# Softmax sums in a decoder's cross-attention: GpSimd adds four key blocks in place of two before TensorE sums them

### What does this kernel compute?

```python
qh, kh, vh = proj(q, W_q, b_q), proj(k, W_k, b_k), proj(v, W_v, b_v)     # 16 heads of 32
scores = jnp.einsum('bhqd,bhkd->bhqk', qh, kh) / jnp.sqrt(jnp.float32(D_K))
scores = jnp.where(m == 0, jnp.float32(NEG_INF), scores)
attn = jax.nn.softmax(scores, axis=-1)                                   # over 1024 keys
context = jnp.einsum('bhqk,bhkd->bhqd', attn, vh)
return context.transpose(0, 2, 1, 3).reshape(B, S, D_MODEL) @ W_o.T + b_o
```

### What does the change do?

GpSimd still adds blocks in pairs, now pair 0 of a quad into slot 0 of `pt_pair` and pair 1 into slot 1, and then adds both slots into slot 1. TensorE sums slot 1 once for four blocks, at the end of the loop's block 2 and block 6 of a half. The last quad has no such addition: TensorE sums both slots. VectorE's copy of the sums moves from block 2 to block 3 and the four reciprocals from blocks 3 to 6 to blocks 4 to 7.

```diff
--- before.py
+++ after.py
@@ -1129,7 +1129,7 @@
     LEAD = 6
     PARTS = 4
     STACKS = 2
-    PAIRS = KB // 2
+    QUADS = KB // 4
     assert UNITS == 2 * KB and NB == 1
 
     masked = -1e9 / SCALE
@@ -1169,7 +1169,7 @@
         mask_rows = sem("mask_rows")
         s_mm = sem("s_mm")
         exp_set = sem("exp_set")
-        pv_mm, pair_set, sum_mm = sem("pv_mm"), sem("pair_set"), sem("sum_mm")
+        pv_mm, pair_set, quad_set, sum_mm = (sem(n) for n in ("pv_mm", "pair_set", "quad_set", "sum_mm"))
         c_mm, c_max = sem("c_mm"), sem("c_max")
         hi_set, parts_set = sem("hi_set"), sem("parts_set")
         mt_mm, mt_evac = sem("mt_mm"), sem("mt_evac")
@@ -1267,11 +1267,16 @@
 
             def pair_sums(g, i):
 
-                n = PAIRS * g + i // 2
+                n = KB // 2 * g + i // 2
+                quad = n // 2
                 pool.wait_ge(exp_set, HT * (KB * g + i) + HT)
-                wait(pool, sum_mm, n - 1)
+                wait(pool, sum_mm if n % 2 else quad_set, quad)
                 pool.tensor_tensor(pt_pair[:, n % 2, :, :], pt[:, (i - 1) % 4, :, :], pt[:, i % 4, :, :], ALU.add
                                    ).then_inc(pair_set, 1)
+                if n % 2 and quad < QUADS * NHALF - 1:
+                    pool.wait_ge(pair_set, n + 1)
+                    pool.tensor_tensor(pt_pair[:, 1, :, :], pt_pair[:, 0, :, :], pt_pair[:, 1, :, :], ALU.add
+                                       ).then_inc(quad_set, 1)
 
             def normalised(g):
                 half = g % 2
@@ -1311,7 +1316,7 @@
                 dve.tensor_copy(max_t[:, :], ps_max[0][0:2 * UNITS, 0, 0:P]).then_inc(mt_evac, 1)
 
             def summed(g):
-                dve.wait_ge(sum_mm, PAIRS * (g + 1))
+                dve.wait_ge(sum_mm, QUADS * (g + 1))
                 wait(dve, inverse_set, PARTS * (g - 1))
                 dve.tensor_copy(sum_s[:, g % 2, :], ps_sum[:, :]).then_inc(sum_set, 1)
 
@@ -1343,7 +1348,7 @@
             maxima_by_rows(0)
             for n in range(KB * NHALF):
                 g, i = divmod(n, KB)
-                if i == 2 and g:
+                if i == 3 and g:
                     summed(g - 1)
                 for of, u in units_at(n):
                     if u == 0 and of > 1:
@@ -1353,8 +1358,8 @@
                         parts_of_maxima(of)
                         if of == NHALF - 1:
                             maxima_by_rows(of)
-                if 3 <= i < 3 + PARTS and g:
-                    inverses(g - 1, i - 3)
+                if 4 <= i < 4 + PARTS and g:
+                    inverses(g - 1, i - 4)
             summed(NHALF - 1)
             for part in range(PARTS):
                 inverses(NHALF - 1, part)
@@ -1430,12 +1435,17 @@
 
             def sums(n):
 
-                pe.wait_ge(pair_set, n + 1)
-                if n % PAIRS == 0:
-                    wait(pe, sum_set, n // PAIRS)
-                for h in range(HT):
-                    last = pe.matmul(ps_sum[h * DK:(h + 1) * DK, :], ones[:, :], pt_pair[:, n % 2, h, :],
-                                     start=n % PAIRS == 0, stop=n % PAIRS == PAIRS - 1)
+                last_quad = n == QUADS * NHALF - 1
+                if last_quad:
+                    pe.wait_ge(pair_set, 2 * n + 2)
+                else:
+                    pe.wait_ge(quad_set, n + 1)
+                if n % QUADS == 0:
+                    wait(pe, sum_set, n // QUADS)
+                for half in (0, 1) if last_quad else (1,):
+                    for h in range(HT):
+                        last = pe.matmul(ps_sum[h * DK:(h + 1) * DK, :], ones[:, :], pt_pair[:, half, h, :],
+                                         start=n % QUADS == 0 and half == 1, stop=n % QUADS == QUADS - 1 and half == 1)
                 last.then_inc(sum_mm, 1)
 
             pe.wait_ge(q_rows_set, 1)
@@ -1468,10 +1478,10 @@
                         maxima_transposed(g - 1)
                         done.append(g - 1)
                     score_rows(g, u)
-                if n % 2 and n > 1:
-                    sums((n - 3) // 2)
+                if n % 4 == 2 and n > 2:
+                    sums((n - 6) // 4)
             values(NHALF - 1, KB - 1)
-            sums(PAIRS * NHALF - 1)
+            sums(QUADS * NHALF - 1)
 
 
 def output_projection_and_gate(nc, ctx, x1, wo, bo, gw1, gb1, x2t, xnt, hs, tw, early, early_in,
```

### What did one profiled run look like?

One profiled execution on the slowest core, in us unless ns is written; L12 is line 12 of the kernel. 1 busy time (PEld: TensorE's weight loads), 2 busy tenths in 40 slices (PEclk: granted clock), 3 DMA queues, 4 the chain that ended last, 5 costly groups with the idle time before them and its releaser, 6 DMA issues. The chain is left out here.

```text
span 1073.0 us, 15878 instructions; the slowest of 8 cores (1057.9 to 1073.0 us)
## 1 busy us (share of the span) xinstructions
PE 888.5 (83%) x6220; PEld 524.4 (49%) x6220; DVE 634.5 (59%) x980; ACT 363.9 (34%) x647; POOL 407.4 (38%) x251
## 2 busy tenths in 40 slices
PE   4999995788888449926998898899864795999997
PEld 3777884566666338812433343333213542444443
DVE  7334105888887264367767777776422708886761
ACT  2332223444443022300544454454542123323231
POOL 4122106766664043350444555374662201442120
PEclk9999997799999779965898898898987896999999
DMA  8021003000010465381501602400008738999901
GB/s 210 20 59 43 18 1 99 3 22 22 23 41 23 110 184 225 138 189 29 117 2 18 133 11 60 89 11 12 12 10 255 268 133 293 338 344 336 379 27 39
DMA packets 38397, 116.61 MB, mean 109 GB/s; under 512 B 7794, under 2 KB 14322, under 8 KB 36276
## 3 DMA queue, kind: packets, MB, share of 16 engines
q1 hardware_dynamic: 38324, 115.60, 35.2%
HBM read 99.73 MB, written 15.86 MB: 108 GB/s over the span
## 5 line engine op out<-in xcount | busy, mean ns | idle before, releaser
L1376 ACT ACTIVATE c_pt<-c_ps_s 128x512 f32<-128x512 f32 x256 | 139.0, 595 | 190.4 <-PE c_ps_s L1391 188.3
L1297 DVE TENSOR_REDUCE c_neg_max<-c_ps_max 128x1 f32<-128x1024 f32 x128 | 154.1, 1220 | 76.7 <-PE c_ps_max L1411 76.4
L1273 POOL TENSOR_TENSOR c_pt_pair<-c_pt 128x2048 f32<-128x2048 f32 x32 | 146.1, 4564 | 105.0 <-ACT c_pt L1376 104.9
L1838 PE MATMUL f_bank<-xnt,f_w 128*128 128x512 f32 x256 | 115.2, 605 | 10.6 <-DVE f_w L1775 10.6
L1411 PE MATMUL c_ps_max<-c_ks,c_qs 98*128 98x512 f32 x256 | 94.0, 464 | 27.6 <-DVE c_ks L1334 18.9
L1391 PE MATMUL c_ps_s<-c_qs,c_ks 100*128 100x512 f32 x256 | 104.5, 477 | 8.2 <-DMA c_qs<-m_rows 5.5
L1391 PEld LDWEIGHTS c_ps_s<-c_qs,c_ks 100*128 100x128 f32 x256 | 43.0, 198 | 112.7 <-ACT c_pt L1376 88.8
L1838 PEld LDWEIGHTS f_bank<-xnt,f_w 128*128 128x128 f32 x256 | 49.6, 194 | 73.2 <-issue 72.4
L295 PE MATMUL t_bank<-t_xnt_hi,t_w_hi 128*128 128x512 f32 x192 | 76.4, 398 | 3.6 <-DVE kq L241 2.1
L1411 PEld LDWEIGHTS c_ps_max<-c_ks,c_qs 98*128 98x128 f32 x256 | 53.4, 220 | 50.6 <-issue 25.0
L295 PE MATMUL t_bank<-t_xnt_lo,t_w_hi 128*128 128x512 f32 x192 | 75.8, 395 | 0.0
(11 more groups left out here) (217 smaller groups left out, 1646.7 us busy)
## 6 DMA issues: line engine op xcount, KB each, us to landing
early<-in_tw SPq DMA_DIRECT2D x9, 3456.0 KB, 34.0
f_tw_s<-in_tw SPq DMA_DIRECT2D x7, 3456.0 KB, 36.4
t_stage<-in_wqkv SPq DMA_DIRECT2D x12, 512.0 KB, 4.3
c_ks<-k_hi SPq DMA_DIRECT2D x8, 512.0 KB, 9.3
c_qs<-q_hi SPq DMA_DIRECT2D x6, 512.0 KB, 10.3
t_xin<-in_x SPq DMA_DIRECT2D x4, 512.0 KB, 7.9
a_xs<-in_x SPq DMA_DIRECT2D x8, 256.0 KB, 3.0
a_stage<-in_wo SPq DMA_DIRECT2D x8, 256.0 KB, 5.1
```

Source lines behind the costliest of these rows:

```text
L1273: pool.tensor_tensor(pt_pair[:, n % 2, :, :], pt[:, (i - 1) % 4, :, :], pt[:, i % 4, :, :], ALU.add).then_inc(pair_set, 1)
L1297: dve.tensor_reduce(neg_max[:, u:u + 1], ps_max[u % 2][:, :, :].rearrange("p t n -> p (t n)"), AX.X, ALU.max, negate=True).then_inc(c_max, 1)
L1376: act.activation(pt[:, i % 4, h, :], ps_s[h % 2][:, :], ACT.Exp, scale=SCALE).then_inc(exp_set, 1)
L1838: i = pe.matmul(bank[4 + GPB * (f % 2) + h][:, :], w[:, f % SPLIT, t * P:(t + 1) * P], xnt[:, t, h * GT:(h + 1) * GT], start=t == 0, stop= ...
```

### How long did it take before?

| | before |
|---|---|
| time, median of 3 runs | 1077.73 us (1074.9 to 1131.9) |
| the profiled execution: time / span of its slowest core | 1074.78 us / 1073.0 us |
| granted clock of the cores, as a share of full speed | 0.909 to 0.925 |
| cross-attention in that span | about 505 to 805 us |
| 620 to 655 us, busy: PE / DVE / ACT / POOL | 31.43 / 25.79 / 16.80 / 19.50 us |
| 760 to 800 us, busy: PE / DVE / ACT / POOL | 31.25 / 10.38 / 21.73 / 27.91 us |

### What was predicted before the run?

TensorE was taken to set the pace, busy some 31 of every 35 us where the change acts. The terms -1 + 7 + 4 were summed to about +9 us: 1086 us expected, 1070 to 1101 in 8 of 10 cases.

### Did it help?

The kernel now needs 0.93% more time.

| | before | after |
|---|---|---|
| time, median of 5 runs | 1078.29 us (1074.90 to 1133.73) | 1088.22 us (1084.96 to 1091.58) |
| ratio after / before, 95% interval | | 1.0093 (1.0055 to 1.0130) |
| span of the slowest core in the profile | 1073.0 us | 1089.8 us |
| granted clock of the cores | 0.909 to 0.925 | 0.895 to 0.903 |

Two of the five runs before, 1131.90 and 1133.73 us, were slow ones, as fall now and then to any of these kernels, and every ratio here compares fast runs alone.

What follows compares the result with a forecast made beforehand.

Steps and rivals of the forecast that it cites:

- 18 us off TensorE: Where the change acts, 15 column-sum groups go, at 1.2 us each or 1.94 us after a turn: about 18 us of TensorE time.
- The last reciprocal 3.6 us later: In each half, the last reciprocal moves from block 6 to behind block 7's second maximum, 3.6 us later; GpSimd waits for it.
- a stall of about 4.5 us of ScalarE: Block 2's exponentials of the next half want to start 1 us earlier, are let go 3.6 us later: about 4.5 us.
- About one more microsecond before block 4: Behind the quad addition and that of blocks 0 and 1, block 4 is let go 15 us after the product starts.
- the falling clock: The granted clock may drop in the new gaps as it does after the turn, making the loss more than about +9 us.
- The quad additions as a burden in the middle halves: GpSimd's 15 more additions, 68 us, fit on average (28.7 of 37.6 us per half), but their order delays block 4 about 1 us.
- The last half, +4 us: Without maxima a block takes 3.2 us and a quad needs 13.7 us of GpSimd, so the end slips about 4 us.
- The sum: Whole kernel: -1 + 7 + 4 = about +9 us, perhaps a little less, or more if the granted clock drops.
- -1 us up to the first product: Before the first wait for the late addition some 5 us are won, less the shift of 3.6: entered as -1.
- +7 over the five halves with a stall: Each middle half pays 4.4 us for the 3.0 us that it saves, +1.5 us; over five halves +7.
- The way to the other side: Late additions absorbed in ScalarE's idle time: the full 16 us come off, about 1062 us; 4% for faster by over 2%.

### Why the prediction came out right, and which of its steps did not

**The main cause.** The change was slower because it moved VectorE's last reciprocal one block later. GpSimd waits for it before it multiplies the context and adds blocks 6 and 7, and ScalarE may not overwrite these blocks until the addition is done. Shown three ways. With the copy of the sums and the reciprocals one block later and nothing else changed, the kernel before took 1092.7 us (ratio 1.0135). The kernel after with GpSimd's product put behind its additions, the work unchanged, took 1066.4 us (0.9896), and with its last two reciprocals put in one block, early, 1070.7 us (0.9900), against 1.0093 for the change as it was. So the late reciprocal costs 1.4% in the kernel before and about 2% in the kernel after, and the removed sum groups give back only about 1%.

**18 us off TensorE: right as work, too large as time.** Sum groups fell from 39.0 us to 20.6 us. But with GpSimd's product behind its addition and the quad additions left out, the kernel gained 1.2%, some 13 us (7 to 18 us by its interval), and its cross-attention only 8.7 us. Behind the stall the groups gave nothing: the cross-attention took 305.9 us with 15 fewer groups and late reciprocals, and 305.3 us with all groups and late reciprocals, at granted clocks of 0.84 and 0.92.

**The last reciprocal 3.6 us later, a stall of about 4.5 us of ScalarE, of which TensorE hides some 1.2 us: right.** Against ScalarE's copy of the context of the same half, GpSimd's product began 3.5 us later with the reciprocals shifted alone and 4.2 us later with the whole change. In five halves of the slowest core ScalarE then waited 4.06 to 4.34 us before block 2, where before there was no such wait. TensorE had a gap of 2.7 to 3.0 us in each of the five, where the forecast makes some 3.3 (4.5 less 1.2).

**About one more microsecond before block 4, from the quad addition: there in three of five halves, and larger.** In these three ScalarE waited 2.2 to 2.3 us before block 4, until the addition of blocks 0 and 1 ended, 15.1 us after the product began (forecast: 15). In the other two TensorE's scores came later than the addition. What differs is the clock: over some 7 us behind the stall before block 2 it was 0.76 in the three and 0.51 to 0.55 in the two, where matmuls of 0.63 us took 1.05 us. So the step is right in kind; the prediction had the falling clock as a remark beside the sum, without a price. The Trainium skill, "TensorE: Matmul & The Clock Gate", section "What's actually happening", tells of two levels, 1.2 and 2.4 GHz, and of the lower one after idle time. The trace agrees on both levels: the granted clock was 0.50 of full speed from 671.3 to 675.9 us, behind such a gap, and 1.00 from 677 us on.

**The quad additions as a burden in the middle halves: wrong in sign.** The forecast had them only delay ScalarE. Yet the change without them took 1093.2 us against 1088.2 us with them; the ratios, 1.0147 and 1.0093, have overlapping intervals, but the cross-attention took 305.9 us against 298.6 us, on every core longer than on any with them. What the prediction lacked is a step outside its sum: at each turn VectorE casts the maxima, a 128x16 tile, and this cast ends only when GpSimd's running addition ends. It took 3.75 us in the kernel before and 0.17 us where GpSimd was idle. The quad additions push the addition of blocks 4 and 5 behind the cast, which then meets only the tail of a quad addition and takes 1.9 us on average; TensorE's wait for the split maxima in the seven turns was 17.7 us without the quad additions and 7.0 us with them. That the cast can cost so much is shown: with one wait that holds GpSimd's addition until the maxima are split, the cast took 0.18 us and the kernel before went to 1044.8 us (ratio 0.9659). That it is the whole of what the quad additions give is argued from these waits and not run by itself. The Trainium skill, "SBUF — State Buffer", section "Who interferes with whom", has the rule: VectorE's copies and casts in a two-port mode and GpSimd's instructions take one port pair in turn, each for its whole length, and the later one is blocked. Casts that end within 0.04 us of the addition, whether they began 0.8 or 3.3 us after it, agree with it; the mode itself stands in no trace.

**The last half, +4 us: nearly right.** From the sixth product to the last the kernel after took 28.9 + 13.9 = 42.8 us and the kernel before 27.7 + 11.9 = 39.6 us, +3.2. The quad additions are in it: the stretch to the seventh product took 28.9 us with them and 25.7 us without.

**The sum.** Forecast were -1 us up to the first product, +7 over the five halves with a stall and +4 at the end; these make +10, where the prediction wrote +9. Measured were 70.7 - 68.5 = +2.2 up to the first product, 185.4 - 179.9 = +5.5 over the five, and +3.2. The first term has the wrong sign: of the 5 us to be won there before the first stall little came, and why was not taken apart. The total, +10 us (forecast 1086 us, measured 1088.2 us), was met with the right main mechanism, but its closeness is in part luck, as errors cancelled: the unpriced clock, the longer wait before block 4 and the smaller worth of a sum group on one side, the shorter cast on the other. The way to the other side that the prediction named, late additions absorbed in ScalarE's idle time, did not come about, as the waits before block 2 show. Whoever takes the quad additions for the burden and drops them gains nothing.

**What stays open.** Why 15 sum groups were worth some 13 us, or 8.7 us within the cross-attention, and not 18 was not taken apart. With GpSimd's product behind its addition and no quad additions, the middle halves ran at 0.91 and 0.95 of full clock (one core), and the cast still took 3.75 us; either may hold some of it.

### What carries over to other kernels?

Before work is moved off the busiest engine, ask which steps are moved with it in program order and who waits for them: here four 0.94 us reciprocals, one block later, cost more than fifteen groups of matmuls gave. When a tiny VectorE instruction takes several microseconds and ends with a long GpSimd instruction, as the cast did here, suspect that it queues for something shared, and try to put it first, by one wait on the engine that is in no hurry. And where TensorE's stream has gaps, price the time behind the gap at the lower clock too.

### What did the hardware show that was not expected?

- A cast of 128x16 elements took 0.17 us with GpSimd idle and up to 3.75 us with an addition of 4.5 us running. One wait that kept the two apart was worth 3.4% of the whole kernel.
- Fewer matmuls need not mean less time: with late reciprocals, four middle halves took 163.5 us with 584 matmul records at a granted clock of 0.84 (138.84 us busy) and 163.8 us with 648 records at 0.92 (140.83 us busy).
- A gap of 2.70 us in TensorE's matmuls was followed by some 6.6 us at the lower level; the same gap in another half was followed by 7 us at 0.76 on average. With the cast ahead of GpSimd's addition, TensorE was busy 126.30 of 129.15 us over the four middle halves, at 1.00.
